# Graph network update with residual layer norm: the last three edge groups' scatters, without waits on each other and without a copy of their row numbers

## The chip, the cores and the metric

The kernel runs on one core of one Trainium2 chip. The metric is the device time of one execution in microseconds (us). The engines are named as the profile names them: PE (TensorE matmul), PEld (its weight load), DVE (VectorE), ACT (ScalarE), POOL (GpSimd) and SP (SyncE, here only an issuer of DMAs). A name with a q behind it (POOLq) is the engine's sequencer, which reads the program and hands work to the engine.

## The reference

There are 50,000 nodes with 256 features `x`, and 12,500 edges with 256 features, sorted by their receiving node `dst`. What is computed, for every node:

```
aggr = segment_sum(edge_attr, dst, 50000)          # most nodes get no edge
h    = relu(concat([x, aggr]) @ W1 + b1)
h    = relu(h @ W2 + b2)
out  = layernorm(x + h @ W3 + b3)                  # eps 1e-5, no scale or shift
```

All in fp32; the kernel splits each operand into a high and a low part and makes three passes of matmuls.

## The kernel before

**Two kinds of steps.** A step is 512 rows (`STEP`), four blocks of 128 (`SUB = 4`). Steps 0 to 97 go over all 50,000 nodes as if none had an edge (`PLAIN = 96` whole ones and two of 424 rows) and store their results in tiles. Steps 98 to 122 are the edge steps: 24 groups of 512 edges and a last one, group 24, of 212 edges in 106 partitions and two blocks. They compute the row of each edge's receiver again, now with its aggregate, and scatter it over the row that is already in `out`. Meanwhile, in slots 44 to 92, the edges' features are summed and added into a table in HBM (`aggr_table`), and the receivers' rows of `x` are collected in `x_edge`.

**Slots.** Every engine runs the same sequence of slots. In slot s, PE does layer 1 of step s, the transposes of step s + 1, layer 2 of step s - 1 and layer 3 of step s - 2; ACT and DVE do relu, the split in two parts, the sum with `x` and the layer norm's statistics in between (`y`, line 829 and on), and normalize step s - 3 (lines 635 and 800). Slots 8 and on run mostly in loops; slots 0 to 7 and the last ones are written out.

**DVE's order in a slot.** The low part of x of step s + 1 (line 655), the low part of layer 1's result of step s (line 663), small work of the layer norm, line 663 again for layer 2's result, the sum (line 829, which waits for layer 3), statistics, and last `xb` (line 299). PE's layer 1 of slot s + 1 waits until the low part of layer 1's result of step s is done.

**The scatter.** In slot s POOL gathers aggregates for group s + 2 - 98 and scatters group f = s - 3 - 98. A scatter is four indirect DMAs (two for group 24) of up to 128 rows of 1 KB; the row numbers stand in `out_i`, a column for each block, and are first copied to `out_at` with `list_rows` (line 483). Between them stand waits: for the row numbers (`out_known`), for the results (`y_done`, `y_part_done`), and for the landing of the group before (`scattered`). `apart()` (line 477) is a semaphore increment of the queue alone.

**Rows that occur twice.** Neighbouring edges often have the same receiver. Where a row number would be written twice, all but one writer get a spare row number, from `nodes` up, which `bounds_check` drops. `own_count` does it for pairs of blocks; `mark_out_count` for blocks 2 and 3 of a group against blocks 0 and 1 (line 702, `n_above`), from the group's `dst` numbers in every partition (`dst_add`, loaded by SP with `load_dst_row`); `mark_out_shift` and `mark_out_row` make the row number from it. Between groups nothing is marked: there the wait for the group before keeps the writes apart.

Of the kernel before, what the change touches and what calls it, by code (L numbers as in the profile page):

```python
# [32 lines left out]
BF16 = mybir.dt.bfloat16  # L33
INT32 = mybir.dt.int32
ALU = mybir.AluOpType
ACT = mybir.ActivationFunctionType

LANES = 128
SUB = 4
STEP = LANES * SUB  # L40
# [35 lines left out]
def bass_gnn_residual_norm(nc, x, src, dst, edges, w1, b1, w2, b2, w3, b3, out):  # L76
# [16 lines left out]
    assert edge_tail == edge_lanes * TAIL_SUB and 0 < edge_lanes <= LANES  # L93
    CHUNKS = GROUPS * SUB + TAIL_SUB
    STEPS = FIRST_EDGE + GROUPS + 1

    ZERO_SUB, CLEAR_RUNS = 2, 5
    CLEAR = LANES * ZERO_SUB * CLEAR_RUNS
# [64 lines left out]
    with ctx:  # L163
        def sb(name, shape, dt=FP32):
            return ctx.enter_context(nc.sbuf_tensor(name, shape, dt))

        def sem(name):
            return ctx.enter_context(nc.semaphore(name))
# [48 lines left out]
        to_spare_all = sb("to_spare_all", [LANES, CHUNKS])  # L217
        below = sb("below", [LANES, CHUNKS])
        n_above = sb("n_above", [LANES, SUB])
        to_spare = sb("to_spare", [LANES, SUB])  # L220
        shift = sb("shift", [LANES, SUB])
        own_shift = sb("own_shift", [LANES, 2])
# [43 lines left out]
        own_shift_done, own_known = sem("own_shift_done"), sem("own_known")  # L266
        n_above_done, out_spare_done, out_shift_done, out_known = (
            sem("n_above_done"), sem("out_spare_done"), sem("out_shift_done"), sem("out_known"))
        cleared = sem("cleared")
        added = sem("added")  # L270

# [49 lines left out]
        def _(sp):  # L321
# [39 lines left out]
            with nc.allow_non_contiguous_dma(reason="two biases of 256 words, once"):  # L361
                for to, b in ((bias1, b1), (bias2, b2)):
# [8 lines left out]
                         dst[GROUPS * STEP:n_edges].rearrange("(p j) -> p j", j=TAIL_SUB)  # L371
                         ).then_inc(dst_loaded, 16)
            load_tile(Step(0, 2))

            sp.wait_ge(constants, 5)

            def slot(s):
                if s.c < CLEARS:
                    sp.dma_start(table[bass.ds(s.count(CLEAR), CLEAR), :].rearrange(
                        "(p n j) d -> p n (j d)", p=LANES, j=ZERO_SUB),  # L380
                        zeros[:, :].unsqueeze(1).to_broadcast([LANES, CLEAR_RUNS, ZERO_SUB * D])
                    ).then_inc(cleared, 16)

                kept = s - 2 - ADD0
                if 0 <= kept.c < PAIRS and (kept.c % 2 == 1 or kept.c == PAIRS - 1):
                    half = kept.c // 2 % 2
                    P, J = (edge_lanes, TAIL_SUB) if kept.c == PAIRS - 1 else (LANES, SUB)
                    reached(sp, x_fetched[half], kept.turns(4, 16 * SUB, 16 * J))
                    rows = x_edge[bass.ds(kept.turns(2) * STEP, P * J), :].rearrange(
                        "(p j) d -> p (j d)", j=J)  # L390
                    for part in lane_parts(P):
                        sp.dma_start(rows[part, :], xg[part, half, 0:J, :].rearrange(
                            "p j d -> p (j d)")).then_inc(x_kept[half], 16)

                ahead = s + 2 - ADD0
                if ahead.c >= 0 and ahead.c % 2 == 0 and ahead.c < PAIRS:
                    gc, group = ahead.c // 2, ahead.turns(2)
                    last = gc == GROUPS

                    reached(sp, sums_done, ahead.count(plus=-2))  # L400
                    load_dst_row(dst_add[:, gc % 2, :], dst_add_loaded[gc % 2], group,
                                 edge_tail if last else STEP)
                    load_edges(gc, group, edge_lanes if last else LANES, TAIL_SUB if last else SUB)

                if is_edge_step(s + 2):
                    f = s + 2 - FIRST_EDGE
                    if f.c == 0:
                        sp.wait_ge(same_done, 2 * PAIRS)
                    reached(sp, out_known, f.count(plus=-1))
                    load_dst_row(dst_add[:, f.slot(2), :], dst_out_loaded[f.slot(2)],  # L410
                                 f.count(), edge_tail if f.c == GROUPS else STEP)

                if s.c % 2 == 1 and s.c + 3 <= PLAIN:
                    reached(sp, x_transposed, s.count(plus=1))
                    reached(sp, xb3_done, s.count(plus=1))
                    load_tile(s + 3)

                if is_edge_step(s + 3):
                    step, f = s + 3, s + 3 - FIRST_EDGE
                    P, J = lanes(step.c), subs(step.c)  # L420
                    if f.c == 0:
                        for n in range(2):
                            sp.wait_ge(x_kept[n], 16 * sum(
                                len(lane_parts(edge_lanes if g == GROUPS else LANES))
                                for g in range(n, GROUPS + 1, 2)))
                    reached(sp, x_transposed, step.count(plus=-3))
                    reached(sp, xb3_done, step.count(plus=-3))
                    rows = x_edge[bass.ds(f.count(STEP), P * J), :].rearrange(
                        "(p j) d -> p (j d)", j=J)
                    for part in lane_parts(P):  # L430
                        sp.dma_start(xin[part, step.c // 2 % 2, step.c % 2, 0:J, :].rearrange(
                            "p j d -> p (j d)"), rows[part, :]
                        ).then_inc(x_edge_loaded[step.slot(RING)], 16)

                done = s - 4
                if done.c >= 0 and done.c % 2 == 0 and done.c <= PLAIN:
                    reached(sp, y_done, done.count(plus=2))
                    reached(sp, y_part_done, done.count(plus=2))
                    if is_tail(done):
                        rows = out[PLAIN * STEP:nodes, :].rearrange("(p j) d -> p (j d)", j=2 * SUB)  # L440
                    else:
                        rows = out[bass.ds(done.turns(2) * (2 * STEP), 2 * STEP), :].rearrange(
                            "(p j) d -> p (j d)", j=2 * SUB)
                    for part in lane_parts(lanes(done.c)):
                        sp.dma_start(rows[part, :], y[part, done.c // 2 % 2, :, :, :].rearrange(
                            "p t j d -> p (t j d)")).then_inc(stored[done.c // 2 % 2], 16)
# [7 lines left out]
        def _(pool):  # L454
# [33 lines left out]
            def slot(s):  # L488
# [44 lines left out]
                if is_edge_step(s - 3):  # L533
                    step, f = s - 3, s - 3 - FIRST_EDGE
                    P, J = lanes(step.c), subs(step.c)
                    if f.c == 0:
                        for n in range(2):
                            pool.wait_ge(stored[n], all_stored(n))
                    reached(pool, out_known, f.count(plus=1))
                    list_rows(out_at, out_at_set, out_i, f.count(SUB), f.slot(2), P, J,  # L540
                              f.count(plus=1))
                    if J > act_norms(step):
                        reached(pool, y_done, step.count(plus=1))
                    reached(pool, y_part_done, step.count(plus=1))
                    if f.c >= 1:
                        reached(pool, scattered[(step - 1).slot(RING)],
                                (f - 1).turns(RING, 16 * SUB, 16 * SUB))
                    apart()
                    for j in range(J):
                        nc.gpsimd.indirect_dma_start(  # L550
                            out=out[:, :], in_=y[0:P, step.c // 2 % 2, step.c % 2, j, :],
                            in_offset=None, out_offset=bass.IndirectOffsetOnAxis(
                                ap=out_at[0:P, f.slot(2), j:j + 1], axis=0),
                            bounds_check=nodes - 1, oob_is_err=False
                        ).then_inc(scattered[step.slot(RING)], 16)

# [87 lines left out]
        def _(dve):  # L644
# [43 lines left out]
            def own_row(pair, group, P, j0):  # L688
# [2 lines left out]
                nc.vector.tensor_tensor(own_i[0:P, cols], own_shift[0:P, :], below[0:P, cols],  # L691
                                        ALU.add).then_inc(own_known, 1)

            def mark_out_count(group, P, J):
                reached(dve, dst_out_loaded[group.slot(2)], group.turns(2, 16, 16))
                reached(dve, out_known, group.count())
                nc.vector.scalar_tensor_tensor(
                    out=to_spare[0:P, 0:J], in0=own_i[0:P, bass.ds(group.count(SUB), J)],
# [9 lines left out]
            def mark_out_shift(group, P, J):  # L708
                reached(dve, n_above_done, group.count(2, J - 2))
                reached(dve, out_spare_done, group.count(plus=1))  # L710
                nc.vector.scalar_tensor_tensor(
                    out=shift[0:P, 0:J], in0=n_above[0:P, 0:J], scalar=1.0,
                    in1=to_spare[0:P, 0:J], op0=ALU.min, op1=ALU.mult).then_inc(out_shift_done, 1)

            def mark_out_row(group, P, J):
# [39 lines left out]
            def slot(s):  # L755
# [91 lines left out]
                    mark_out_row(*out_group)  # L847
                if exists(s + 1):
                    add_bias3(dve, nc.vector, s + 1)

            run_slots(dve, slot)

# [125 lines left out]
```

## Time and profile before

| | |
|---|---|
| median of 3 runs | 1314.68 us (1314.43 to 1315.13) |
| the profiled execution's own time | 1314.39 us |
| its span, first to last instruction | 1312.6 us |
| PE busy | 1271.3 us, 97% |
| DVE busy | 1158.1 us, 88% |
| ACT busy | 980.4 us, 75% |
| POOL busy | 510.1 us, 39% |
| granted clock of PE, mean | 0.991 |
| DMA | 256.70 MB, mean 196 GB/s |

The own time is what a run measures; it is 1.79 us more than the span. Busy shares say which engine sets the pace over the whole, not at an end. The views used are the busy times by stretch, the chain of waits that ended last, the timeline of one engine, the list of instructions by line and form, and the view of one source line.

### The profile page before, as it was taken

The page shows a single profiled execution, that of the slowest core. Times are in us where ns is not written, and L with a number is a line of the kernel's source. Part 1 is how long each engine was busy: PE and PEld are TensorE (multiplying, and loading weights), DVE is VectorE, ACT ScalarE, POOL GpSimd, SP SyncE. Part 2 cuts the span into 40 slices and gives each one's busy share as a digit, 9 for nine tenths or more (in the row PEclk, how much of TensorE's full clock was granted, in tenths as well). Part 3 has the DMA queues.
Part 4 walks back from the last instruction along what each step waited for, and adds up shares of the span by engine and source line. Part 5 has one row for each costly group of instructions (what it writes and reads, how often), then busy time and mean ns, then how long its engine had stood idle before and what let it go on. Part 6 is the DMA issues. An engine that isn't in the chain of part 4 may idle for free.

```text
span 1312.6 us, 25871 instructions
## 1 busy us (share of the span) xinstructions
PE 1271.3 (97%) x7662; PEld 1120.8 (85%) x7662; DVE 1158.1 (88%) x2538; ACT 980.4 (75%) x1703; POOL 510.1 (39%) x528
## 2 busy tenths in 40 slices
PE   6999999999999999999999999999999999999991
PEld 5888888888888888888888888888998888888880
DVE  4888888888888999999999999999978888888882
ACT  5787878787878788878888888888866666656561
POOL 0000000000000555655655656556233666767654
PEclk9999999999999999999999999999999999999996
DMA  9566776677653668777687787786533444344421
GB/s 292 187 243 240 269 260 240 242 264 261 247 212 145 199 198 253 205 214 245 205 225 227 201 248 207 210 244 173 179 119 112 130 121 141 131 137 139 135 74 47
DMA packets 94277, 256.70 MB, mean 196 GB/s; under 512 B 17174, under 2 KB 31248, under 8 KB 81852
## 3 DMA queue, kind: packets, MB, share of 16 engines
q1 hardware_dynamic: 63408, 207.28, 45.2%
q0 software_dynamic: 30816, 48.78, 16.7%
q8 instruction: 26, 0.43, 0.1%
q14 instruction: 27, 0.22, 0.1%
HBM read 116.43 MB, written 142.03 MB: 197 GB/s over the span
## 4 chain that ended last, share of the span: by engine, by line
PE 95%; issue 1%; DMA 1%; ACT 1%; DVE 1%; POOL 1%; POOLq 0%; DVEq 0%
PE z L894 57%; PE z L935 26%; PE xT L862 10%; PE xT L949 3%; POOL out_dram L550 1%; DMA out_dram<-y,out_at 1%; DMA xin<-in_x_dram 0%; DVE h_lo L663 0%; ACT h_hi L580 0%; ACT z L582 0%; ACT x_hi L572 0%; DVE x_lo L655 0%; DVE y L829 0%; ACT y L635 0%; DVE above L702 0%
## 5 line engine op out<-in xcount | busy, mean ns | idle before, releaser
L580 ACT ACTIVATE h_hi<-z,bias 128x512 fp32r<-128x512 f32 (+1 forms) x492 | 339.7, 690 | 196.9 <-PE z L894 189.8
L582 ACT ACTIVATE z<-z,bias 128x512 f32<-128x512 f32 (+1 forms) x492 | 324.6, 660 | 0.0
L663 DVE TENSOR_TENSOR h_lo<-z,h_hi 128x1024 fp32r<-128x1024 f32 (+1 forms) x246 | 297.3, 1208 | 3.0 <-ACT z L582 2.9
L655 DVE TENSOR_TENSOR x_lo<-xT,x_hi 128x1024 fp32r<-128x1024 f32 (+1 forms) x122 | 148.4, 1217 | 74.3 <-ACT x_hi L572 72.6
L512 POOL DMA_INDIRECT aggr_table<-sums,add_at x98 | 166.4, 1698 | 110.6 <-DMA aggr_table<-sums,add_at 68.7
L935 PE MATMUL z<-hi_w,h_hi 128*128 128x256 f32 (+1 forms) x980 | 198.7, 283 | 2.1 <-DVE y L829 2.1
L935 PE MATMUL z<-hi_w,h_lo 128*128 128x256 f32 (+1 forms) x980 | 196.6, 281 | 0.0
L935 PE MATMUL z<-lo_w,h_hi 128*128 128x256 f32 (+1 forms) x980 | 196.6, 282 | 0.0
L635 ACT ACTIVATE y<-y,minus_mean,rstd 128x256 f32<-128x256 f32 (+1 forms) x344 | 183.0, 595 | 1.1 <-DVE minus_mean L778 1.1
L834 DVE BATCH_NORM_STATS2 stats<-y 128x6 f32<-128x256 f32 (+1 forms) x490 | 172.2, 414 | 6.1
L935 PEld LDWEIGHTS z<-hi_w,h_hi 128*128 128x128 f32 (+1 forms) x980 | 159.0, 189 | 12.2 <-issue 2.2
L483 POOL COPY x_from<-dst_i 128x4 int32 (+2 forms) x25 | 19.1, 763 | 377.6 <-DMA aggr_table<-zeros 377.6
L894 PE MATMUL z<-h_hi,hi_w 128*128 128x512 f32 (+2 forms) x492 | 164.3, 415 | 0.0
L829 DVE TENSOR_TENSOR y<-z,xb 128x1024 f32<-128x1024 f32 (+2 forms) x123 | 149.3, 1214 | 11.4 <-PE z L935 11.4
L894 PE MATMUL z<-x_hi,hi_w1x 128*128 128x512 f32 (+1 forms) x488 | 153.2, 395 | 1.1 <-DVE h_lo L663 1.1
L894 PE MATMUL z<-h_hi,lo_w 128*128 128x512 f32 (+2 forms) x492 | 154.3, 395 | 0.0
L894 PE MATMUL z<-h_lo,hi_w 128*128 128x512 f32 (+2 forms) x492 | 153.6, 393 | 0.0
L894 PE MATMUL z<-x_lo,hi_w1x 128*128 128x512 f32 (+1 forms) x488 | 152.9, 394 | 0.0
L894 PE MATMUL z<-x_hi,lo_w1x 128*128 128x512 f32 (+1 forms) x488 | 152.4, 394 | 0.0
L299 DVE TENSOR_TENSOR xb<-xin,bias 128x1024 f32<-128x1024 f32 (+2 forms) x123 | 150.2, 1221 | 0.2
L935 PEld LDWEIGHTS z<-hi_w,h_lo 128*128 128x128 f32 (+1 forms) x980 | 149.8, 187 | 0.0
L935 PEld LDWEIGHTS z<-lo_w,h_hi 128*128 128x128 f32 (+1 forms) x980 | 149.2, 187 | 0.0
(82 smaller groups left out, 2046.2 us busy)
## 6 DMA issues: line engine op xcount, KB each, us to landing
aggr_table<-zeros SPq DMA_DIRECT2D x40, 1280.0 KB, 9.8
out_dram<-y SPq DMA_DIRECT2D x48, 1024.0 KB, 4.0
xin<-in_x_dram SPq DMA_DIRECT2D x47, 1024.0 KB
dst_add<-in_dst_dram SPq DMA_DIRECT2D x48, 256.0 KB, 4.2
e_in<-in_edge_attr_dram SPq DMA_DIRECT2D x24, 512.0 KB, 5.1
x_edge<-xg SPq DMA_DIRECT2D x24, 512.0 KB
xin<-x_edge SPq DMA_DIRECT2D x24, 512.0 KB, 5.0
xg<-in_x_dram,x_from POOLq DMA_INDIRECT x98
```

The lines of the kernel that those rows point to most:

```text
L299: vector.tensor_tensor(xb3[0:P, step.slot(RING), 0:J, :], xin[0:P, step.c // 2 % 2, step.c % 2, 0:J, :], bias3[0:P, :].unsqueeze(1).to_bro ...
L512: nc.gpsimd.indirect_dma_start(out=table[:, :], in_=sums[0:P, pair.slot(2), j, :], in_offset=None, out_offset=bass.IndirectOffsetOnAxis(ap ...
L580: nc.scalar.activation(hi[:, step.slot(2), m, 0:N], z[:, m, 0:N], ACT.Relu, bias=bias[:, m:m + 1]).then_inc(high_done, 1)
L582: nc.scalar.activation(z[:, m, 0:N], z[:, m, 0:N], ACT.Relu, bias=bias[:, m:m + 1]).then_inc(relu_done, 1)
L635: last = nc.scalar.activation(rows, rows, ACT.Identity, bias=minus_mean[0:P, j:j + 1], scale=rstd[0:P, j:j + 1])
L655: nc.vector.tensor_tensor(lo[:, :, 0:N], xT[:, :, 0:N], hi[:, :, 0:N].bitcast(FP32), ALU.subtract).then_inc(x_split, 1)
L663: nc.vector.tensor_tensor(lo[:, step.slot(2), :, 0:N], kept[:, :, 0:N], hi[:, step.slot(2), :, 0:N].bitcast(FP32), ALU.subtract).then_inc( ...
L829: nc.vector.tensor_tensor(rows, z3[0:P, 0:J, :], xb3[0:P, step.slot(RING), 0:J, :], ALU.add).then_inc(y_summed, 1)
L834: nc.vector.bn_stats(stats[0:P, j, :], rows[:, j, :]).then_inc(stats_done, 1)
L862: last = nc.tensor.transpose(xT[:, k, j * P:(j + 1) * P], of[0:P, j, k * LANES:(k + 1) * LANES], identity[0:P, 0:P])
L894: last = nc.tensor.matmul(z[:, m, 0:N], w, v, start=n == 0, stop=n == len(passes) - 1)
L935: last = nc.tensor.matmul(z3[0:P, j, :], v, w, start=n == 0, stop=n == len(passes) - 1)
```

## The change

It does three things.

1. **Marks between groups.** The last three groups are 22, 23 and 24. SP loads the `dst` numbers of groups 22 and 23 into the two halves of `dst_add` in its preamble, behind the tile of step 2. In slots 2 to 7 DVE counts, one instruction a slot at the slot's end (`count_written`), for each of group 23's four blocks how often its rows occur in group 22 (512 numbers), and for each of group 24's two blocks how often in groups 22 and 23 (1,024 numbers). `mark_out_shift` of groups 23 and 24 adds that count to `n_above` first.
2. **Waits.** The scatters of groups 23 and 24 no longer wait for the landing of the group before. Group 22's still waits for group 21's.
3. **Row numbers.** The scatters of groups 22, 23 and 24 read them from `out_i`; the copy to `out_at` and the wait for it are left out. SP's `dst` load for group 24 (106 KB) falls away, as nothing reads it.

```diff
+    CLOSE = GROUPS - 1
...
+        written = sb("written", [LANES, SUB + TAIL_SUB, 2, STEP], BF16)
+        n_written = sb("n_written", [LANES, 2, SUB])
+        n_both = sb("n_both", [LANES, SUB])
...
             load_tile(Step(0, 2))
+            for n in range(2):
+                load_dst_row(dst_add[:, (CLOSE - 1 + n) % 2, :], written_loaded[n], CLOSE - 1 + n,
+                             STEP)
...
                     reached(sp, sums_done, ahead.count(plus=-2))
+                    if gc < 2:
+                        sp.wait_ge(n_written_done, SUB + TAIL_SUB)
...
-                    load_dst_row(dst_add[:, f.slot(2), :], dst_out_loaded[f.slot(2)],
-                                 f.count(), edge_tail if f.c == GROUPS else STEP)
+                    if f.c < GROUPS:
+                        load_dst_row(dst_add[:, f.slot(2), :], dst_out_loaded[f.slot(2)],
+                                     f.count(), STEP)
...
                     reached(pool, out_known, f.count(plus=1))
-                    list_rows(out_at, out_at_set, out_i, f.count(SUB), f.slot(2), P, J,
-                              f.count(plus=1))
+                    if f.c < CLOSE - 1:
+                        list_rows(out_at, out_at_set, out_i, f.count(SUB), f.slot(2), P, J,
+                                  f.count(plus=1))
+                        rows_of = out_at[:, f.slot(2)]
+                    else:
+                        rows_of = out_i[:, f.c * SUB:f.c * SUB + J]
...
-                    if f.c >= 1:
+                    if 1 <= f.c < CLOSE:
                         reached(pool, scattered[(step - 1).slot(RING)],
                                 (f - 1).turns(RING, 16 * SUB, 16 * SUB))
...
-                                ap=out_at[0:P, f.slot(2), j:j + 1], axis=0),
+                                ap=rows_of[0:P, j:j + 1], axis=0),
...
+            def count_written(n):
+
+                group, j = (CLOSE, n) if n < SUB else (GROUPS, n - SUB)
+                P = LANES if n < SUB else edge_lanes
+                which = slice((CLOSE - 1) % 2, (CLOSE - 1) % 2 + 1) if n < SUB else slice(0, 2)
+                for m in range(2 if group == GROUPS else 1):
+                    dve.wait_ge(written_loaded[m], 16)
+                nc.vector.tensor_scalar(
+                    written[0:P, n, 0:which.stop - which.start, :], dst_add[0:P, which, :],
+                    dst_f[0:P, group * SUB + j:group * SUB + j + 1], None, ALU.is_equal, ALU.add,
+                    accum_out=n_written[0:P, group - CLOSE, j:j + 1]).then_inc(n_written_done, 1)
...
+                n = n_above
+                if group.c >= CLOSE:
+                    dve.wait_ge(n_written_done, SUB + TAIL_SUB)
+                    nc.vector.tensor_tensor(n_both[0:P, 0:J], n_above[0:P, 0:J],
+                                            n_written[0:P, group.c - CLOSE, 0:J], ALU.add
+                                            ).then_inc(n_both_done, 1)
+                    dve.wait_ge(n_both_done, group.c - CLOSE + 1)
+                    n = n_both
...
                 if exists(s + 1):
                     add_bias3(dve, nc.vector, s + 1)
+                if 2 <= s.c < 2 + SUB + TAIL_SUB:
+                    count_written(s.c - 2)
```

## Rows read from the trace of the kernel before

**Rows 1.** Busy time by stretch: PE, PEld, DVE, ACT, POOL; granted clock, DMA share, GB/s.

```profile
88.00:300.00 212.00, 212.00 (x1275) 186.69 (x1274) 186.86 (x368) 171.99 (x295) 0.00 (x0) 1.00 0.71 249
...
1285.00:1312.60 27.60, 0.31 (x3) 0.08 (x1) 3.29 (x15) 2.78 (x6) 11.23 (x12) 0.58 0.14 43
```

**Rows 2.** The chain that ended last, from 1296 us: start, us, what.

```profile
1295.87 2.39 DMA out_dram<-y,out_at
...
1298.38 2.52 issue
```

**Rows 3.** Timeline of POOL at the end: start us, us, instruction, idle before.

```profile
1288.66 0.98 POOL L550 DMA_INDIRECT out_dram<-y,out_at  x1 [0.30 <-issue]
1289.62 0.22 POOL L483 COPY out_at<-out_i 128x4 int32<-128x4 int32 x1
1292.00 0.98 POOL L550 DMA_INDIRECT out_dram<-y,out_at  x1 [2.16 <-DMA out_dram<-y,out_at]
...
1295.87 0.99 POOL L550 DMA_INDIRECT out_dram<-y,out_at  x1 [0.30 <-issue]
...
1301.15 1.59 POOL L550 DMA_INDIRECT out_dram<-y,out_at  x1 [4.10 <-issue]
```

**Rows 4.** Line 477 between 1285.9 and 1289 us: the queue's next apart().

```profile
L477 POOLq EVENT_SEMAPHORE  x1: 17/17/17, 1286.2 to 1286.2; - x1
```

**Rows 5.** Line 550 after 1298 us: the last group's two scatters.

```profile
L550 POOL DMA_INDIRECT out_dram<-y,out_at x2: 1581/1586/1591, 1301.2 to 1303.0; - x2
...
DMA to landing us min/median/max: 5.3/6.0/6.6
```

**Rows 6.** Timeline of ACT at the end: when the groups' y are ready.

```profile
1275.60 1.11 ACT L635 ACTIVATE y<-y,minus_mean,rstd 128x256 f32<-128x256 f32 x2
...
1281.67 1.10 ACT L635 ACTIVATE y<-y,minus_mean,rstd 128x256 f32<-128x256 f32 x2
...
1286.08 1.09 ACT L635 ACTIVATE y<-y,minus_mean,rstd 128x256 f32<-128x256 f32 x2 [0.44 <-DVE minus_mean L778]
...
1289.23 1.09 ACT L635 ACTIVATE y<-y,minus_mean,rstd 106x256 f32<-106x256 f32 x2 [0.45 <-DVE minus_mean L778]
```

**Rows 7.** Timeline of DVE in slots 7 and 8.

```profile
79.01 1.22 DVE L663 TENSOR_TENSOR h_lo<-z,h_hi 128x1024 fp32r<-128x1024 f32 x1
...
82.20 1.22 DVE L829 TENSOR_TENSOR y<-z,xb 128x1024 f32<-128x1024 f32 x1 [0.24 <-PE z L935]
...
87.20 1.23 DVE L655 TENSOR_TENSOR x_lo<-xT,x_hi 128x1024 fp32r<-128x1024 f32 x1 [0.86 <-ACT x_hi L572]
```

**Rows 8.** Timeline of PE: the first matmul of slot 8.

```profile
82.00 0.63 PE L894 MATMUL z<-x_hi,hi_w1x 128*128 128x512 f32 x2
```

**Rows 9.** Timeline of DVE at the start of slot 4.

```profile
49.85 1.23 DVE L655 TENSOR_TENSOR x_lo<-xT,x_hi 128x1024 fp32r<-128x1024 f32 x1 [0.17 <-ACT x_hi L572]
```

**Rows 10.** DVE by line and form: count, busy us, mean ns, idle before.

```profile
L788 DVE TENSOR_TENSOR e_lo<-e_in,e_hi 128x512 fp32r<-128x512 f32 x48 | 33.2, 692 | 0.0
L674 DVE SCALAR_TENSOR_TENSOR same<-dst_add,dst_f,upto 128x256 fp32r<-128x256 int32 x48 | 32.4, 674 | 0.0
...
L674 DVE SCALAR_TENSOR_TENSOR same<-dst_add,dst_f,upto 128x128 fp32r<-128x128 int32 x48 | 20.1, 418 | 0.0
...
L718 DVE TENSOR_TENSOR out_i<-shift,own_i 128x4 f32 x12 | 2.0, 164 | 1.5
```

**Rows 11.** Timeline of the start: SP's second tile, PE's transposes of step 4.

```profile
19.14 0.33 SPq L331 DMA_DIRECT2D xin<-in_x_dram  x1
...
38.09 1.03 PE L862 MATMUL xT<-identity,xin 128*128 128x128 f32 x8
```

**Rows 12.** Busy time in a stretch of the start; the last but one column is the DMA share.

```profile
32.00:35.00 3.00, 3.00 (x25) 2.92 (x24) 2.62 (x3) 1.77 (x3) 0.00 (x0) 1.00 0.16 60
```

**Rows 13.** Timeline of POOL: one of the longest scatters.

```profile
1223.24 1.99 POOL L550 DMA_INDIRECT out_dram<-y,out_at  x1 [0.30 <-issue]
```

**Rows 14.** Timeline of DVE at the same moment.

```profile
1223.14 1.23 DVE L299 TENSOR_TENSOR xb<-xin,bias 128x1024 f32<-128x1024 f32 x1
```

More of the change, by code:

```diff
@@ L268, in bass_gnn_residual_norm @@
             sem("n_above_done"), sem("out_spare_done"), sem("out_shift_done"), sem("out_known"))
+        written_loaded = [sem(f"written_loaded{n}") for n in range(2)]
+        n_written_done, n_both_done = sem("n_written_done"), sem("n_both_done")
         cleared = sem("cleared")
@@ L692, in own_row @@
                                         ALU.add).then_inc(own_known, 1)
+            def count_written(n):
[8 more added lines that the diff above has]
+                    accum_out=n_written[0:P, group - CLOSE, j:j + 1]).then_inc(n_written_done, 1)
             def mark_out_count(group, P, J):
-                reached(dve, dst_out_loaded[group.slot(2)], group.turns(2, 16, 16))
+                if group.c < GROUPS:
+                    reached(dve, dst_out_loaded[group.slot(2)], group.turns(2, 16, 16))
                 reached(dve, out_known, group.count())
@@ L710, in mark_out_shift @@
                 reached(dve, out_spare_done, group.count(plus=1))
+                n = n_above
[6 more added lines that the diff above has]
+                    n = n_both
                 nc.vector.scalar_tensor_tensor(
-                    out=shift[0:P, 0:J], in0=n_above[0:P, 0:J], scalar=1.0,
+                    out=shift[0:P, 0:J], in0=n[0:P, 0:J], scalar=1.0,
                     in1=to_spare[0:P, 0:J], op0=ALU.min, op1=ALU.mult).then_inc(out_shift_done, 1)
```

## The prediction, made before the changed kernel was run

> **What bounds the kernel now.** I read the busy times by stretch first. From 88 to 300 us PE is busy without a gap, and so it is in every stretch up to the last tens of microseconds; in the last 27.6 us it does next to nothing, and POOL is busy for 11.23 us [rows 1]. So there are two places: up to about 1283 us whatever holds PE up costs time one for one, and behind it the end belongs to POOL's scatters. The chain of waits says the same: its last pieces are a landing of 2.39 us, a stretch of 2.52 us called issue, and the last group's scatters [rows 2]. Then I read POOL's own timeline there. Group 22's last scatter starts at 1288.66 and ends at 1289.64. The copy of group 23's row numbers follows at 1289.62. Group 23's scatters start only at 1292.00, and group 24's at 1301.15, which is 4.29 us behind the end of the one before, 1296.86 [rows 3]. Inside a group the gap is 0.30 us each time [rows 3]. The last landing comes 6.6 us after the last start [rows 5].
>
> Is anything but the waits late there? The results are not. Line 635 ends for group 22 at 1282.77, for group 23 at 1287.17, for group 24 at 1290.32 [rows 6], all ahead of the starts that they release.
>
> **The change, part by part: the end.** Group 22 keeps its wait for group 21's landing, so its scatters stay where they are, to 1289.64. For group 23 the copy and the wait go. What is left between it and group 22 is the engine's gap. Below nothing it can't be. The least is the 0.30 us inside a group. The most is what POOL needs from a standing start: the queue's preparation of a first scatter, at most the 0.95 us from the landing (1288.66 + 2.39 = 1291.05, with the length that [rows 2] show) to 1292.00. I take 0.30, because the queue runs ahead of its engine: at 1286.2, while group 22's second scatter has just begun (two starts, 2 x 1.29 us, before the one at 1288.66), it is already at the next group's line 477, with all four scatters handed on [rows 3, 4]. Group 23's results, at 1287.17, come 2.5 us before its scatters are due. So group 23 starts at 1289.64 + 0.30 = 1289.94 instead of 1292.00, that is 2.06 us earlier, and ends at 1294.80 instead of 1296.86.
>
> For group 24 the gap of 4.29 us has three parts: the wait for the landing (1295.87 + 2.39 = 1298.26), 0.1 us of queue work, and then a preparation of 2.8 us before the scatter starts at 1301.15, of which 2.52 is the piece called issue [rows 2, 3]. That preparation is the queue's, and no DMA or engine is named as what ended it. If the queue can do it while group 23's scatters run, it costs nothing. It can begin when group 24's results are there, 1290.32, and would be over by 1293.2, ahead of 1294.80. This holds even if only two scatters may stand behind the running one, as [rows 4] show: it then begins at group 23's third start, 1292.52, and is over at 1295.3, 0.2 us late. So group 24 starts at 1294.80 + 0.30 = 1295.10 instead of 1301.15: 6.05 us earlier. Its own two scatters, 1.59 us each, and its landing of 6.6 us [rows 5] are untouched, and everything behind moves with them. The gain at the end is 6.05 us. The bounds of the preparation are 0 and its whole 2.8 us in series: the start is then at 1294.80 + 2.80 = 1297.60, a gain of 3.55.
>
> **What is added near the end.** In slots 121 and 122 DVE adds two 4-column sums with a wait for themselves, each about 0.16 us like line 718's [rows 10], say 0.3 with the wait. They come behind the statistics of the slot and ahead of `xb`. The next thing that POOL needs from DVE is group 21's normalization, and ACT's part of it ends last, at 1276.71 [rows 6], behind ACT's own work, not DVE's (no release by DVE stands at the row, as it does for groups 23 and 24). Group 22's results are ready at 1282.77 [rows 6] and are used at 1283.8 (first start 1288.66 - 3 x 1.29 = 1284.79, less a preparation of 0.95), so 0.3 us is hidden under the landing that stays. Uncovered it would cost 0.3. The `dst` load of group 24 that falls away is on no path.
>
> **What is added at the start.** SP issues two loads of 256 KB in its preamble. They stand behind step 2's tile and ahead of the table's clearing. SP's next tile load, for step 4, goes out at 19.14 and its rows are used at 38.09 [rows 11]; by 32 to 35 us the DMA engines are down to a share of 0.16 [rows 12]. So there are at least 3 us of slack, 35 to 38.09, and half a megabyte at the 249 GB/s of the next stretch [rows 1] takes 2.1. Hidden; if the cover were gone, 2.1 us.
>
> DVE's six counts are the real question. The trace has no contiguous int32 operand. Nearest from below is a contiguous fp32 instruction: 0.69 us for 512 columns, and 1.22 for 1,024 [rows 7, 10]. Nearest from above is line 674, int32 numbers four apart with an accumulated output: 0.42 us for 128, 0.67 for 256, so 2.0 ns a number and 0.16 fixed [rows 10], which makes 1.19 for 512 and 2.21 for 1,024. I take the lower, since the added counts read their numbers one after the other, as the fp32 rows do, and have one operand where line 674 has two.
>
> On that choice the row alone leaves open whether it is the distance or the accumulation that doubles line 674's time. The Trainium skill (SBUF — State Buffer, under Door 1: The DMA port swizzle) says that accesses keep full bandwidth when they hit one 16-byte line again, four fp32 words, and that each new line costs. By that rule line 674's numbers, one to a line, are the slow case and the added counts the fast one, 0.69 and 1.22 us, nothing lost; by line 674's rate taken as it is, the sum below loses 1.7 us.
>
> What do they cover? DVE has 0.86 us idle before line 655 in each slot and 0.24 before line 829 [rows 7]; before slot 4 only 0.17 [rows 9]. Late work hurts PE only through line 663: it ends at 80.23 and PE's layer 1 starts at 82.00 [rows 7, 8], a slack of 1.77. With the lower durations the two long counts are 1.22 - 0.86 = 0.36 late each, 0.24 of it is taken back, and the most is 0.5: hidden under the 1.77. With the upper ones: slot 4 is 1.02 late, slots 5 and 6 gain 0.33 and give back 0.24 each, to 1.2, slot 7 gains 1.35 to 2.3, so PE stalls 0.55; slot 8 is 2.9 late, another 1.1. Together 1.7 us at most. I put 0.
>
> **Sum.** -6.05 (end) + 0 (counts; up to +1.7) + 0 (loads) + 0 (the two sums). Against the profiled execution: its span 1312.6 becomes 1306.5 and its own time 1314.39 becomes 1308.3. That execution is 0.29 us under the median, so the median becomes 1314.68 - 6.05 = 1308.6.
>
> **The rivals.**
> - *The preparation stays in series.* The queue would need the engine empty before a group with 106 partitions. For it: the 2.52 us stand alone in the trace and nothing names them. Against it: the queue is seen ahead [rows 4]. Gain 3.55: 1311.1.
> - *The counts stall PE.* Line 674's rate holds for them. For it: they too compare int32 and accumulate. Gain 6.05 - 1.7 = 4.35: 1310.3.
> - *The waits move.* The queue or the rings hold group 23 back just as long as before, for instance until group 22's descriptors are drained. For it: nothing in the rows; against it: inside a group the next scatter starts 1.3 us behind the last, well before the 2.4 us landing. Gain 0 to 2: 1313 to 1314.7.
> - *Slower: scatters that take longer.* Some of the 128-row scatters took 1.99 us instead of 0.98 [rows 13]. If reading the numbers from `out_i`, or running with others in flight, did that to all ten scatters of the three groups, they would cost 10.1 us and the change would lose 4: 1318.7. It decides from 0.6 us a scatter on. Against it: the long one begins 0.1 us behind an `xb` on DVE, two operands in SBUF [rows 14], and none runs in the tail, since `xb` belongs to step s + 1 and the steps are over from slot 122 on. The Trainium skill (SBUF — State Buffer, Who interferes with whom) has that as a rule: a DVE instruction with two SBUF inputs contends with a GpSimd one that reads SBUF. By that rule these scatters stay at 0.98 us, the trace agrees with its 1.99, and the time is 1308.6; by the long row applied to all it would be 1318.7.
>
> **Chances.** Forecast 0.66; preparation in series 0.13; counts stall PE 0.11; waits move 0.06; slower 0.04. What this kernel's measurement can tell from no change is about 0.2%, 2.6 us. The first three are faster by more: 0.90; the fourth is the same: 0.06; 0.04 slower. The range reaches over the first three cases: down 1.0 us below the forecast, for the scatter of runs and gaps a little shorter, up to 1311.1 plus the same scatter: 1307.6 to 1311.8.
>
> **What the new profile would show.** Group 23's first scatter 0.30 us behind group 22's last, group 24's first 0.30 behind group 23's last, with the 2.5 us of preparation seen in POOLq during group 23's scatters; no copies for groups 22 to 24. Counts of 0.7 and 1.2 us on DVE in slots 2 to 7, and the PE layer of slot 9 at the time it had before. The prediction is wrong if the gap before group 24 is over 1 us, if a count takes near 2 us, or if PE's layers come later from slot 8 on.

## The result, and the profile after

The changed kernel took 1309.05 us in the median of 6 runs (1308.51 to 1310.86), the kernel before beside it 1314.91 (1314.18 to 1316.79). The ratio is 0.9951, with a 95% interval of 0.9941 to 0.9961. By the medians it is 5.9 us faster (by the ratio 6.4, with an interval of 5.1 to 7.8), where 6.05 were forecast and a time of 1308.6.

The profiled execution, however, has a span of 1309.1 us, only 3.5 below the 1312.6 of before. The reading has to explain both numbers. First POOL's timeline at the end of the changed kernel, from group 22's first scatter on (start us, us, instruction, idle before):

```profile
1287.14 0.98 POOL L566 DMA_INDIRECT out_dram<-y,out_i  x1 [2.38 <-DMA out_dram<-y,out_at]
1288.43 1.08 POOL L566 DMA_INDIRECT out_dram<-y,out_i  x1 [0.30 <-issue]
...
1291.10 0.99 POOL L566 DMA_INDIRECT out_dram<-y,out_i  x1 [0.30 <-issue]
1292.39 0.99 POOL L566 DMA_INDIRECT out_dram<-y,out_i  x1 [0.30 <-issue]
...
1296.26 0.99 POOL L566 DMA_INDIRECT out_dram<-y,out_i  x1 [0.30 <-issue]
1297.55 1.59 POOL L566 DMA_INDIRECT out_dram<-y,out_i  x1 [0.30 <-issue]
1299.45 1.58 POOL L566 DMA_INDIRECT out_dram<-y,out_i  x1 [0.30 <-issue]
```

Where [rows 3] had gaps of 2.36 and 4.29 us in front of group 23 (1292.39 here) and group 24 (1297.55 here), there are now ten scatters in one row with 0.30 between them, and no copy. Group 22's wait for group 21's landing is still there, 2.38 us. From group 22's first start to the end of the span it was 1312.6 - 1284.8 = 27.8 us, and is now 1309.1 - 1287.1 = 22.0: 5.8 us less.

The preparation of 2.5 us, which was a piece of the chain in [rows 2], is not gone. The view of line 566 between 1292.6 and 1295.3 us shows the queue's two moves for group 24, with what POOL does meanwhile (first and last start behind the durations):

```profile
L566 POOL DMA_INDIRECT out_dram<-y,out_i x3: 986/986/986, 1292.4 to 1295.0; - x3
L566 POOLq MOVE  x2: 29/29/29, 1292.6 to 1295.2; - x2
```

The first move stands at 1292.6, right behind the end of group 24's normalization, the second at 1295.2, as far apart as the 2.52 us before. Group 23's scatters run over it, and group 24's turn comes only at 1297.55.

Then the start. The first scatter of group 22 is 2.35 us later than before, and all of it comes from the first 23 us. PE's timeline has two marks there, the first matmul of layer 1 in slot 1 and the transposes of step 2; before:

```profile
18.06 0.70 PE L894 MATMUL z<-a_hi,hi_w1x 128*128 128x512 f32 x2 [2.68 <-DVE h_lo L663]
20.95 1.03 PE L862 MATMUL xT<-identity,xin 128*128 128x128 f32 x8
```

and after:

```profile
19.09 1.19 PE L933 MATMUL z<-a_hi,hi_w1x 128*128 128x512 f32 x2 [2.68 <-DVE h_lo L679]
23.29 1.03 PE L901 MATMUL xT<-identity,xin 128*128 128x128 f32 x8
```

So 1.03 us are lost ahead of slot 1's layer 1, and 1.31 more in it. Of the first part 0.17 is the first tile's later arrival (PE's first transposes at 5.87 instead of 5.71); the rest is layer 1 of slot 0, in which the clock's records have the upper level from 15.2 us on instead of 13.1. For the second part these are the busy times of two stretches there (PE, PEld, DVE, ACT, POOL, then PE's granted clock, DMA share, GB/s), of the kernel before:

```profile
18.00:20.00 2.00, 1.94 (x8) 1.62 (x9) 1.05 (x1) 0.20 (x1) 0.00 (x0) 1.00 1.05 409
20.00:22.00 2.00, 2.00 (x14) 1.76 (x13) 0.00 (x0) 1.89 (x4) 0.00 (x0) 1.00 1.05 409
```

and of the changed one:

```profile
18.00:20.00 2.00, 0.91 (x2) 0.84 (x3) 2.00 (x2) 0.00 (x0) 0.00 (x0) 0.65 1.05 408
20.00:22.00 2.00, 2.00 (x6) 1.54 (x5) 0.08 (x1) 0.00 (x0) 0.00 (x0) 0.50 1.05 410
```

In this execution the granted clock fell from 2.4 to 1.2 GHz at 18.6 us, while PE waited, for 3.4 us, and PE made 6 matmuls between 20 and 22 us where the other made 14. Of the later kernels that have the same loads and counts, some profiled executions show such a fall ("copies kept") and some don't ("waits kept", "marks only"), so the change does not bring it by itself. The kernel before has one profiled execution only, without a fall; that its slower times, 1316.52 and 1316.79, come from one is likely but not shown.

Last the added counts on DVE, in the view of their line (min, median and max ns):

```profile
L717 DVE TENSOR_SCALAR_CACHE_REDUCE written<-dst_add,dst_f x6: 737/742/1275, 41.9 to 88.6; 128x512 bf16<-128x512 int32 x4, 106x1024 bf16<-106x1024 int32 x2
L717 DVE DVE_READ_ACCUMULATOR written<-dst_add,dst_f x6: 81/83/84, 42.5 to 89.8; 128x1 f32 x4, 106x1 f32 x2
```

They take 0.74 us (the median, 512 numbers) and 1.27 us (the longest, 1,024 numbers). PE's layer 1 of slots 8 and 9, the place that a late DVE would hold up [rows 8], starts at 84.33 and 93.67 in PE's timeline:

```profile
84.33 0.63 PE L933 MATMUL z<-x_hi,hi_w1x 128*128 128x512 f32 x2
...
93.67 0.63 PE L933 MATMUL z<-x_hi,hi_w1x 128*128 128x512 f32 x2
```

That is 9.34 us apart, the slot's own length, with no idle time in front of either: nothing stalled. Both are 2.33 us later than in the kernel before (82.00 in [rows 8]), which is the loss of the start.

### The profile page after: what moved, and what is told of

Same layout as the page of the kernel before. It is cut to its first block, busy times and chain, and to the rows that moved or that the text cites. A ratio compares the mean times of both kernels' runs of the same rounds, so it can differ in the third digit from the quotient of the medians.

```text
span 1309.1 us, 25878 instructions
## 1 busy us (share of the span) xinstructions
PE 1273.5 (97%) x7662; PEld 1122.4 (86%) x7662; DVE 1162.1 (89%) x2552; ACT 980.3 (75%) x1703; POOL 512.5 (39%) x525
## 4 chain that ended last, share of the span: by engine, by line
PE 97%; DVE 1%; issue 1%; ACT 1%; POOL 0%; DMA 0%; ACTq 0%; POOLq 0%; DVEq 0%
PE z L933 57%; PE z L974 27%; PE xT L901 10%; PE xT L988 3%; POOL out_dram L566 0%; DMA xin<-in_x_dram 0%; DVE y L866 0%; DVE h_lo L679 0%; ACT h_hi L596 0%; DVE stats L871 0%; ACT x_hi L588 0%; ACT z L598 0%; DVE x_lo L671 0%; DVE mean_var L880 0%; ACT std L626 0%
```

## The experiments

Three questions were open. Which part of the change brings the gain at the end? What do the marks cost at the start, and what decides a count's time? And what is the 2.5 us of preparation, since it no longer ended anything but was still there?

| kernel | median us (runs) | ratio to before, 95% interval |
|---|---|---|
| copies kept | 1314.19 (10) | 0.9984, 0.9974 to 0.9993 |
| waits kept | 1315.50 (10) | 0.9997, 0.9987 to 1.0007 |
| marks only | 1316.25 (10) | 0.9999, 0.9989 to 1.0008 |
| counts four apart | 1310.21 (4) | 0.9955, 0.9938 to 0.9971 |
| all lanes | 1304.04 (5) | 0.9917, 0.9903 to 0.9931 |
| all lanes, waits kept | 1310.56 (5) | 0.9959, 0.9944 to 0.9974 |
| all lanes, again | 1303.62 (4) | 0.9901, 0.9885 to 0.9918 |
| all lanes, one wait filled | 1303.97 (4) | 0.9903, 0.9887 to 0.9920 |
| all lanes, three waits filled | 1303.27 (4) | 0.9900, 0.9884 to 0.9917 |
| group 23 over 106 partitions | 1322.58 (1) | |

The kernel before took 1314.29 to 1317.45 us beside them.

**Copies kept.**

```diff
                     else:
-                        rows_of = out_i[:, f.c * SUB:f.c * SUB + J]
+                        last = f.c - (CLOSE - 1)
+                        list_rows(out_close, out_at_set, out_i, f.count(SUB), last, P, J,
+                                  f.count(plus=1))
+                        rows_of = out_close[:, last]
```

> The changed kernel with the copies of the row numbers kept for groups 22 to 24 (into a buffer of their own), waits for the landings gone. Theory (the queue must run ahead of its engine for the gain, and a copy that it waits for stops it): group 23's first scatter comes 1.3 us behind group 22's last end (0.2 copy, 1.1 preparation) instead of 0.30, and group 24's preparation of 2.8 us stands in series behind its copy, so about 3.1 us instead of 0.30. Against the changed kernel 3.8 us slower, against the kernel before about 2.2 us faster. Rival (only the waits matter, the copy costs what it lasts): two gaps of 0.5, 0.4 us slower than the changed kernel.

POOL's timeline of this kernel around the two gaps:

```profile
1291.38 0.98 POOL L570 DMA_INDIRECT out_dram<-y,out_close  x1 [0.30 <-issue]
1292.35 0.22 POOL L496 COPY out_close<-out_i 128x4 int32<-128x4 int32 x1
1293.57 0.98 POOL L570 DMA_INDIRECT out_dram<-y,out_close  x1 [1.00 <-ACT y L655]
...
1297.44 0.98 POOL L570 DMA_INDIRECT out_dram<-y,out_close  x1 [0.30 <-issue]
1298.40 0.22 POOL L496 COPY out_close<-out_i 106x2 int32<-106x2 int32 x1
1301.63 1.59 POOL L570 DMA_INDIRECT out_dram<-y,out_close  x1 [3.01 <-issue]
```

The gaps are 1.21 and 3.21 us, together 3.8 more than 0.30 twice; the kernel is 0.16% or 2.1 us faster than before (0.9 to 3.4). So taking away the waits alone brings about a third. A copy of 0.22 us adds 0.91 and 2.91 us to the gaps of 0.30, four and thirteen times its length, because the queue waits for it: its first move for group 23 stands at 1292.8, behind the copy's end at 1292.57. It can't get to the next scatter's preparation before the engine is done with the last.

**Waits kept.**

```diff
-                    if 1 <= f.c < CLOSE:
+                    if f.c >= 1:
```

> The changed kernel with the waits for the landing kept for groups 23 and 24, copies gone. Theory: the landing ends last in both gaps, the copy was hidden under it, and the preparation of 2.8 us is behind the wait again. Gaps of 2.36 and 4.29 us as in the kernel before; time as before, 0 to 0.2 us off. Rival (the copy's wait set part of the gap): gaps shorter by 0.2 us each or more.

```profile
1288.85 0.99 POOL L566 DMA_INDIRECT out_dram<-y,out_i  x1 [0.30 <-issue]
1292.21 0.98 POOL L566 DMA_INDIRECT out_dram<-y,out_i  x1 [2.38 <-DMA out_dram<-y,out_i]
...
1296.09 0.99 POOL L566 DMA_INDIRECT out_dram<-y,out_i  x1 [0.30 <-issue]
1301.47 1.59 POOL L566 DMA_INDIRECT out_dram<-y,out_i  x1 [4.40 <-issue]
```

Gaps of 2.38 and 4.40 us and the time of before. Without the copies alone nothing is gained: the copy had run under the landing. By the two gaps in the profiled executions (6.65 us together before), taking away the copies alone is worth nothing (6.78), the waits alone 2.2 us (4.42), and both 6.05 (0.60).

**Marks only.** Both conditions undone, so that copies and waits are those of before.

> The changed kernel with both the waits and the copies kept: only the marks are left (two loads, six counts, two sums). Theory: all hidden, time as before within 0.3 us, counts of 0.74 and 1.27 us and no PE layer of slots 8 to 10 more than 9.34 us behind the last. Rival (the start costs): a loss of up to 2.3 us, which is how much later PE's layer of slot 3 came in the changed kernel's profile.

The ratio is 0.9999, within 0.11% either way, and PE's layer 1 of slots 8 and 9 comes at 82.49 and 91.83, 9.34 apart. The loads, the counts and the two sums cost nothing that can be measured. This also answers the rival: the profile of this kernel had no fall of the clock and its layers come only 0.49 us later than before, as its transposes of step 2 do (21.44 against 20.95). Its runs lie in two clusters, 1314.48 to 1315.50 and 1317.01 to 1317.73, as those of before do, 1314.45 to 1314.95 and 1316.54 to 1317.44.

**Counts four apart.** The numbers are the same, only the order in which DVE reads them differs.

```diff
+                halves = which.stop - which.start
+                marks = written[0:P, n, 0:halves, :].rearrange("q t k -> q (t k)")
+                rows = dst_add[0:P, which, :].rearrange("q t k -> q (t k)")
                 nc.vector.tensor_scalar(
-                    written[0:P, n, 0:which.stop - which.start, :], dst_add[0:P, which, :],
+                    marks.rearrange("q (j p) -> q j p", j=SUB),
+                    rows.rearrange("q (p j) -> q j p", j=SUB),
```

> The changed kernel with the six counts reading their numbers four apart instead of one after the other, the same numbers and results. Theory (distance doubles the time of a number, not accumulation): 1.2 us for 512 and 2.2 for 1,024, and PE stalls by 1.7 us or less in slots 8 and 9. Rival (accumulation or int32 costs, not distance): 0.74 and 1.27 as before, no stall.

```profile
L720 DVE TENSOR_SCALAR_CACHE_REDUCE written<-dst_add,dst_f x6: 1122/1136/2075, 39.4 to 86.8; 128x512 bf16<-128x512 int32 x4, 106x1024 bf16<-106x1024 int32 x2
```

PE's layer 1 of slots 8, 9 and 10:

```profile
81.86 0.39 PE L937 MATMUL z<-x_hi,hi_w1x 128*128 128x512 f32 x1
```
```profile
91.31 0.47 PE L937 MATMUL z<-x_hi,hi_w1x 128*128 128x512 f32 x1
```
```profile
100.74 0.39 PE L937 MATMUL z<-x_hi,hi_w1x 128*128 128x512 f32 x1
```

The same instruction on the same int32 numbers with the same accumulation takes 1.14 and 2.07 us instead of 0.74 and 1.27. From 512 to 1,024 numbers that is 1.8 ns a number against 1.04. It is the distance, not the accumulation and not the type, and the rule of the Trainium skill (SBUF — State Buffer, Door 1: The DMA port swizzle) on 16-byte lines agrees. The stall that the prediction's upper bound put at 1.7 us is there, but smaller: 9.45 and 9.43 us between the layers instead of 9.34, 0.2 us in all. The bound took the full durations end to end; in the timeline each count holds DVE for 1.05 and 2.0 us, from its start to the next instruction's. A short count thus fits into the idle time of a slot, 0.86 + 0.24 = 1.10 us [rows 7], and no delay builds up before the two long ones, where the bound had 1.2 us by slot 6. In the time, 1308.24 to 1311.67 us, 0.2 us can't be seen.

**All lanes.** Group 24's two scatters run over all 128 partitions; the 22 added ones are given row numbers that lie outside the output, so that nothing more is written.

```diff
+            nc.vector.tensor_copy(out_i[:, GROUPS * SUB:CHUNKS], spare[:, 0:TAIL_SUB]
+                                  ).then_inc(dst_f_known, 1)
...
                     apart()
+                    P = LANES
                     for j in range(J):
                         nc.gpsimd.indirect_dma_start(
```

> The changed kernel with group 24's two scatters over all 128 partitions instead of 106; the 22 others carry spare row numbers, which the bounds check drops. Theory (106 partitions cost: they take 1.59 us to issue and 6.6 to land, because they spread badly over the DMA engines): issue 0.98, start to start 1.29 instead of 1.90, landing 2.4 instead of 6.6; 4.8 us faster than the changed kernel. Rival (the long landing belongs to the last scatter of the program, whatever its shape): 0.6 us faster.

```profile
1294.14 0.98 POOL L567 DMA_INDIRECT out_dram<-y,out_i  x1 [0.30 <-issue]
1295.42 0.98 POOL L567 DMA_INDIRECT out_dram<-y,out_i  x1 [0.30 <-issue]
1296.71 0.99 POOL L567 DMA_INDIRECT out_dram<-y,out_i  x1 [0.30 <-issue]
```

and from the view of that line from 1295 us on:

```profile
DMA to landing us min/median/max: 2.4/2.4/2.4
```

The last group now looks like the others: 0.98 us instead of 1.59, and 2.4 us to landing instead of the 5.3 to 6.6 of [rows 5]. From group 22's first start, 1285.01, to the end of the span, 1302.0, it is 17.0 us against 22.0: 5.0 us less, where 4.8 were expected. The Trainium skill (DMA: Bandwidth & Descriptors, Why a DMA increments its semaphore by 16 and not by 1) says that a transfer is spread over the largest number of engines up to 16 that divides the slowest dimension of both its sides; for 106 that would be 2, for 128 it is 16. The landings agree with it, and so does the DMA share: in the changed kernel it is 0.13, two of 16, from 1304.5 to 1305.5 us, where only the last scatter is still landing, while here it reaches 0.58 between 1297.0 and 1297.5. No view counts the engines of one transfer, so the number of engines is argued; that the 106 partitions cause the time is shown. With 1304.04 and, in another set of runs, 1303.62 us this kernel beats both.

**All lanes, waits kept, and group 23 over 106 partitions.** The first puts back the waits of groups 23 and 24 in the kernel with all lanes. The second takes the kernel "waits kept" and gives group 23's scatters 106 partitions; 88 rows are left out.

```diff
                     apart()
+                    if f.c == CLOSE:
+                        P = edge_lanes
                     for j in range(J):
```

> The same as the kernel with all lanes, with the waits for the landing kept for groups 23 and 24. Theory (106 partitions are the cause of the preparation of 2.8 us before group 24's first scatter): it falls to 0.95 as for the other groups, the gap before group 24 from 4.29 to about 2.4 us. Rival (the place in the program is the cause): the gap stays 4.3 us.

> The changed kernel with the waits for the landings kept for groups 23 and 24, and group 23's four scatters over 106 of their 128 partitions, so that 88 of its rows are left as the plain steps wrote them. Theory (106 partitions cost the queue 2.5 us each time): the gap before group 23 grows from 2.4 to 4.3 us, its scatters take 1.59 us each and their landing more than 5 us. Rival (the place of group 24 at the program's end is the cause): gap and landing as for the other groups, 2.4 us both.

POOL's timeline of the first:

```profile
1297.72 0.98 POOL L567 DMA_INDIRECT out_dram<-y,out_i  x1 [0.30 <-issue]
1301.07 0.98 POOL L567 DMA_INDIRECT out_dram<-y,out_i  x1 [2.36 <-DMA out_dram<-y,out_i]
1303.48 0.98 POOL L567 DMA_INDIRECT out_dram<-y,out_i  x1 [1.43 <-issue]
```

and of the second, at group 23 (1297.36) and group 24 (1310.12):

```profile
1291.96 0.99 POOL L568 DMA_INDIRECT out_dram<-y,out_i  x1 [0.30 <-issue]
1297.36 1.59 POOL L568 DMA_INDIRECT out_dram<-y,out_i  x1 [4.42 <-issue]
...
1310.12 1.56 POOL L568 DMA_INDIRECT out_dram<-y,out_i  x1 [5.54 <-issue]
```

with the queue's two moves ahead of each, first those of group 23, then those of group 24:

```profile
L568 POOLq MOVE  x2: 29/29/29, 1294.6 to 1297.1; - x2
```
```profile
L568 POOLq MOVE  x2: 29/29/29, 1309.2 to 1309.9; - x2
```

The preparation of 2.5 us went where the first scatter over 106 partitions went: with 128 it is gone from group 24 (a gap of 2.36), and with 106 it comes to group 23 (4.42). But group 24, which had the same 106 partitions behind it, needed only 0.65 us between its moves. So it is paid once, at the first of this line's scatters over 106 partitions, and the theory of 2.5 us each time was half wrong. It is not paid by every first use of 106 partitions: in the kernel before, group 24's gather of aggregates (line 527, at 1252.51) had 1.02 us of idle in front of it and the additions to the table (line 512, at 914.35) 1.12, where the ones before them over 128 had 0.85 and 0.97. These two kinds carry no bounds check. Whether the cost belongs to the first use or to each change from 128 to 106 partitions is not told apart, as no run changes back and forth. The long landing does come each time: 5.3 to 6.0 us. One thing stays open: with all lanes and the waits, the second scatter of group 24 started 1.43 us behind the end of the first instead of 0.30. No run here tells why.

**Filled waits.** Transposes of the identity into a result that nobody reads were put into PE's first waits, on top of "all lanes".

```diff
+            def fill(n):
+                for _ in range(n):
+                    nc.tensor.transpose(z3[:, 0, 0:LANES], identity[:, :], identity[:, :])
...
+                if s.c == 1:
+                    fill(20)
```

> The kernel with all lanes once more, as the base of the two with filled waits. Theory (a fall of PE's granted clock in the first 25 us comes in some executions and costs 2.0 to 2.3 us): times in two clusters, near 1303.8 and near 1306.0.

> The kernel with all lanes, and 20 transposes of the identity that nobody reads in PE's wait of 2.7 us before its layer 1 of slot 1. Theory (the wait is what PE did before its clock fell): no fall in the first 25 us, all times near 1303.8. Rival (the fall has another cause): two clusters as before.

> The same with 14 such transposes before the first tile lands and 9 between PE's first two rounds of transposes, where it waits 2.4 us. Theory (PE's work brings the clock up earlier): full clock before 13 us, the first transposes and layer 1 at the upper rate, about 1 to 2 us faster than with the one filled wait. Rival: PE is held by the loads there and nothing changes, or the added transposes delay it by up to 1 us.

The times leave the question open. In this set not one of the four runs of "all lanes" lay near 1306 (1303.34 to 1303.90), so that there was nothing for the filled wait to remove; it took 1303.40 to 1304.43. Its profiled execution is one hint: the full clock came at 15.8 us, as late as where "copies kept" fell again (15.9), and did not fall. One execution shows no cause. With the early fills the full clock was granted at 8.2 us instead of 14.5, and PE's second round of transposes took 1.06 us:

```profile
7.43 1.52 PE L948 MATMUL z<-identity 128*128 128x128 f32 x9
10.10 1.06 PE L904 MATMUL xT<-identity,xin 128*128 128x128 f32 x8 [1.14 <-DVE x_lo L672]
```

instead of 1.94 in "all lanes". In the profiled executions the transposes of step 2 follow at 20.73 us, against 21.56 without fills and 22.11 with the one filled wait. The four times, 1303.02 to 1303.90, overlap both others: the median is 0.35 us below "all lanes" and 0.70 below the one filled wait, of the expected 1 to 2.

## Why the prediction was right

- **The gaps.** Both are 0.30 us, as forecast. Group 23's results were there 2.9 us ahead of its start (1289.45 to 1292.39), group 24's 5.0 us (1292.54 to 1297.55).
- **The preparation.** It was put under group 23's scatters, to begin when group 24's results are there and to end 1.6 us ahead of need (1293.2 to 1294.80). It began at 1292.6 and its second move came 2.1 us ahead of the end of group 23's last scatter, 1297.25. The rival that it stays in series is refuted for this kernel, and "copies kept" shows that it is right as soon as the queue is held.
- **The sum.** From group 22's first start to group 24's last it was 1303.05 - 1284.79 = 18.26 us and is 1299.45 - 1287.14 = 12.31: 5.95 less, against 6.05. The missing 0.1 us is group 22's second scatter, 1.08 us instead of 0.98. It does not come from reading `out_i`, as "marks only" with its copies has it too (1.10); why stays open.
- **The counts.** The lower durations were right, 0.69 and 1.22 forecast, 0.74 and 1.27 measured. "Marks only" confirms that they are hidden. Two of the terms for the upper case were too large: the time that a count holds DVE, and with it the stall, 1.7 us against 0.2. One of the prediction's signs of being wrong, PE's layers coming later from slot 8 on, is met by the letter in the profiled execution (84.33 against 82.00), but not by a stall: the delay is there from step 2's transposes on, and does not grow.
- **The slower rival.** The scatters kept 0.98 us with others in flight and with `out_i` as their list. The rule on two SBUF operands (the Trainium skill, SBUF — State Buffer, Who interferes with whom) agrees: no `xb` runs there.
- **What was not in it.** The range went down by 1.0 us for the scatter of runs. The same kernel's executions differ by more, about 2 us. In the profiled execution 2.3 us went in the first 23 us, nearly all of it with the clock, which the prediction left out. That the median moved by 5.9 all the same has some luck in it: of six times, four were low and two high on both sides. The prediction of 1308.3 for the profiled execution met an execution in which the clock fell, 1310.86; the median, 1309.05, lay 0.45 above the forecast.

## What to carry to other kernels

Where the queue of POOL can run ahead, the preparation of its DMAs is free; anything it must wait for, a landing or a copy of 0.2 us, puts the whole preparation in series, and taking away only one of two such waits may bring nothing. Read the gap in front of a DMA in pieces: landing, queue work, preparation, and see which of them stay if the wait goes. Before making waits cheaper in a program's tail, look at the shape of its last DMA: here 106 instead of 128 partitions cost 5.0 us, nearly as much as the change gained.

## What the runs showed of the hardware

- The first of the result scatters over 106 partitions cost the queue 2.5 us between two moves (kernel before, 1298.4 to 1300.9); the next group of the same shape 0.65 ("group 23 over 106 partitions"); those over 128 partitions 0.5 ("all lanes, waits kept", 1300.3 to 1300.8).
- A 128-row scatter of 1 KB rows took 0.98 us and landed in 2.4; one of 106 rows took 1.59 and landed in 5.3 to 6.7.
- An int32 count on DVE took 1.04 ns a number when the numbers stand one behind the other, and 1.8 when they stand four apart.
- PE's clock reached its upper level at 13.0 to 15.9 us in the profiled executions without early fills, and at 8.2 with them. In four of them it fell to 1.2 GHz once more at 18.0 to 19.4 us, for 3.4 or 6.8 us, while PE waited for its layer 1 of slot 1. In the others without fills PE had the same wait of 2.7 us and the clock stayed, so that the wait alone doesn't decide it. The four are those in which the upper level had come latest, at 14.6 to 15.9 us; in the others without fills it came at 13.0 to 14.5. The times of the kernel before and of "marks only" fall into two clusters about 2 us apart.
